# No barrier between an attention stage and a feed-forward stage: one map of SBUF, early loads, last tiles moved into the next stage's steps

## The edit

All tensors get fixed places in one map of SBUF, so that each tensor of stage C lies over named tensors of stage B. `stage_done` is gone; each engine waits for the last users of what its own tensors lie over. SyncE loads `w1q` when the last group's first phase is done, the first transposed rows beside it, and `w2q` when the last attention matmul is done. The pieces of the last three tiles run at the end of the first 30 steps of stage C. The padding rows are stored at the start. The scales no longer go through HBM: TensorE multiplies a broadcast column of `dqcols` with the identity, and ScalarE copies the result to `dqs`, once a group.

```diff
-LAST_SLOT = 24 * NAG + 30
+NSLOT = 24 * NAG
+LADDER_STEPS = 30
...
+    SIZES = {"small": 3616, "win": 32768, "wdx": 32768 + 16640, "wout": 32768,
+             "stream": RS * 4 * SW, "tern": 8192, "mid": 23936, "z": 16640, "ladder": 24576}
...
+    w1q = at("win", "w1q", [128, 8 * DH], F8)
+    w2q = at("wout", "w2q", [128, 32 * H], F8)
+    hact = at("wdx", "hact", [128, RING * GW])
...
+    def wait_stream_done(eng):
+
+        for item in STREAM[-RS:]:
+            wait_used(eng, *item)
+
+    def wait_attention(eng, ph):
+
+        eng.wait_ge(attn_mm, 24 * (NAG - 1) + 8 * (ph + 1))
+
+    def wait_ladder(eng):
+
+        eng.wait_ge(lad_v, LV * NT)
+        eng.wait_ge(lad_a, LA * NT)
+        eng.wait_ge(lad_g, LG * NT)
+        eng.wait_ge(r1_st, 16 * NT)
+        eng.wait_ge(r1q_st, 16 * (NT + 1))
...
-        sp.nop().then_inc(stage_done, 1)
-
-    def sp_group_loads(sp, g):
+    def sp_group_r1q(sp, g):
+
         a0 = g * GW
         if g >= 2:
             sp.wait_ge(m1_mm, NP * (g - 1))
+        sp.wait_ge(r1q_st, 16 * (2 * g + 4))
         for c in range(8):
             sp.dma_start(out=r1qg[g % 2][:, c * RQW:(c + 1) * RQW],
                          in_=r1q_hbm[a0:a0 + RQW, c * 128:(c + 1) * 128],
                          transpose=True).then_inc(r1t_ld[g % 2], 16)
-        if g == 0:
-            sp.wait_ge(dq_st, 16)
-        if g >= 2:
-            sp.wait_ge(h_ev, NP * (g - 1))
-        row = dq_hbm.rearrange("a b -> (a b)")[a0 + 1:a0 + 1 + HW]
-        sp.dma_start(out=dqs[g % 2][:], in_=row.partition_broadcast(128)
-                     ).then_inc(dqs_ld[g % 2], 16)
...
     def sp_stage_c(sp):
-        sp.wait_ge(dq_mv, 1)
-        sp.dma_start(out=dq_hbm[:], in_=dqrow[:]).then_inc(dq_st, 16)
+        for i in range(4):
+            sp.wait_ge(tb_st[i], 16 * NU // 4)
+        wait_attention(sp, 0)
...
             if qd == 0:
-                sp_group_loads(sp, 0)
-        sp_group_loads(sp, 1)
+                wait_stream_done(sp)
+                sp_group_r1q(sp, 0)
+        sp_group_r1q(sp, 1)
+        for i in range(4):
+            sp.wait_ge(tb_st[i], 16 * 2 * NU // 4)
+        wait_attention(sp, 2)
...
             g2 = L - 2
+            if g2 == 0:
+                wait_ladder(sp)
...
+    def pe_dq(pe, g):
+
+        pe.wait_ge(lad_g, LG * (2 * g + 3))
+        if g >= 2:
+            pe.wait_ge(mx_v, 3 * (g - 2) + 1)
+        for t, c0, c1 in ((2 * g, 1, 128), (2 * g + 1, 0, 128), (2 * g + 2, 0, 3)):
+            o = (t - 2 * g) * 128 + c0 - 1
+            mm = pe.matmul(ps_t[:, o:o + c1 - c0],
+                           dqcols[:, t:t + 1].to_broadcast([128, 128]), s_idf[:, c0:c1],
+                           start=True, stop=True)
+        mm.then_inc(dq_mm, 1)
...
     def pe_stage_c(pe):
-        pe.wait_ge(stage_done, 1)
-        pe.transpose(ps_t[0:NT, 0:128], dqcols[:], s_idf[:]).then_inc(dq_tr, 1)
+
+        pe.wait_ge(z_ev, 8 * NAG)
+        pe.wait_ge(gate_sg, 2 * (NPRE + NAG))
+        pe.wait_ge(gate_u, NPRE + NAG)
+        pe.wait_ge(fin_v, 2)
+        pe_dq(pe, 0)
...
+            if tile_piece(NSLOT + i, 0) is not None:
+                pe_transposes(pe, tile_piece(NSLOT + i, 0))
+            if i == 2 * NP:
+                pe.wait_ge(lad_v, LV * NT)
...
+            if p == DQP and L + 1 < NG:
+                pe_dq(pe, L + 1)
             if p == MXP and 0 <= q < NG:
-                if q == 0:
-                    pe.wait_ge(dq_mv, 1)
                 pe.wait_ge(h_max, (NP + 1) * (q + 1))
+                pe.wait_ge(dq_cp, min(L, NG - 1) + 1)
...
     def dve_stage_c(v):
-        v.wait_ge(stage_done, 1)
-        v.memset(mhalf[:], -0.5).then_inc(cw_v, 1)
+        wait_stream_done(v)
+        wait_attention(v, 2)
+        v.wait_ge(t2_cast, 2 * NU)
+        for i in range(4):
+            v.wait_ge(tb_st[i], 16 * 2 * NU // 4)
...
                 dve_o_half(v, k // 2, k % 2)
+            if i < LADDER_STEPS:
+                dve_tile(v, NSLOT + i)
...
+    def act_dq(a, g):
+        a.wait_ge(dq_mm, g + 1)
+        if g >= 2:
+            a.wait_ge(h_ev, NP * (g - 1))
+        a.activation(dqs[g % 2][:], ps_t[:, 0:HW], AF.Copy).then_inc(dq_cp, 1)
+
     def act_stage_c(a):
-        a.wait_ge(stage_done, 1)
-        a.wait_ge(cw_v, 2)
+        wait_stream_done(a)
+        wait_attention(a, 2)
+        a.wait_ge(t2_cast, 2 * NU)
+        a.wait_ge(cw_v, 1)
...
+            if i == 0:
+                act_dq(a, 0)
...
+            if p == DQP + 1 and L + 1 < NG:
+                act_dq(a, L + 1)
+            if i < LADDER_STEPS:
+                act_tile(a, NSLOT + i)
+            if i == LADDER_STEPS:
+
+                wait_ladder(a)
...
-        for slot in range(8, LAST_SLOT):
-            g, r = divmod(slot, 24)
+        for slot in range(8, NSLOT + LADDER_STEPS):
             pool_tile(gp, slot)
```

More of the change, by code:

```diff
@@ L47 @@
 MXP = 4
+DQP = 10
 QUANT_AT = {5: 0, 6: 1, 8: 2, 9: 3, 11: 4, 12: 5, 14: 6, 15: 7}
@@ L168, in build_nc @@
     w2q_hbm = nc.dram_tensor("w2q_hbm", [DH, H], F8, kind="Internal").ap()
-    dq_hbm = nc.dram_tensor("dq_hbm", [NT, 128], F32, kind="Internal").ap()
     r1_hbm = nc.dram_tensor("r1_hbm", [EXT, H], F32, kind="Internal").ap()
@@ L175, in build_nc @@
     st_c = contextlib.ExitStack()
-    def sb(stack, name, shape, dt=F32):
-        return stack.enter_context(nc.sbuf_tensor(name, shape, dt))
     def psum(stack, name, shape):
@@ new lines, in build_nc, with at @@
+    start, fill = {}, {}
+    off = (nc.sbuf_base + 31) // 32 * 32
+    for reg, size in SIZES.items():
+        start[reg] = fill[reg] = off
+        off += size
+    def at(reg, name, shape, dt=F32):
+        size = 4 if dt == F32 else 1 if dt == F8 else 2
+        for n in shape[1:]:
+            size *= n
+        t = nc.alloc_sbuf_tensor_at(name, shape, dt, offset=fill[reg])
+        fill[reg] += (size + 31) // 32 * 32
+        assert fill[reg] <= start[reg] + SIZES[reg], (name, reg)
+        return t
@@ new lines, in build_nc @@
+    s_idf = at("small", "s_idf", [128, 128])
+    s_mean = at("small", "s_mean", [128, 2])
+    dqcols = at("small", "dqcols", [128, NT])
+    s_convw = at("small", "s_convw", [128, 3 * 32])
+    s_convb = at("small", "s_convb", [128, 32])
+    s_cw = at("small", "s_cw", [128, 3 * 32])
+    s_mhalf = at("small", "s_mhalf", [128, 1])
+    acol = [at("small", f"acol{i}", [128, 8]) for i in range(2)]
+    tcl = [at("small", f"tcl{i}", [128, 12]) for i in range(2)]
+    s_qmask = at("small", "s_qmask", [128, NT])
@@ new lines, in build_nc @@
+    s_qm127 = at("small", "s_qm127", [128, NT])
+    s_hsel = at("small", "s_hsel", [GM, 1])
+    s_ones = at("small", "s_ones", [128, 128])
+    s_binc = at("small", "s_binc", [128, 8])
+    s_boutc = at("small", "s_boutc", [128, 8])
+    tacc = at("small", "tacc", [128, 2 * NU])
+    tsum = at("small", "tsum", [128, 2])
+    trec = at("small", "trec", [128, 2])
+    hs0 = at("small", "hs0", [S, 1])
+    bG = at("small", "bG", [GM, 1])
+    bgate = at("small", "bgate", [GM, 1])
+    bbc = at("small", "bbc", [128, 8])
@@ new lines, in build_nc @@
+    bst = [at("small", f"bst{i}", [128, 12]) for i in range(2)]
+    mv = [at("small", f"mv{i}", [128, 2]) for i in range(2)]
+    lc = at("small", "lc", [128, 16])
+    W_hi, W_lo = [], []
+    for reg, n in (("win", "Win"), ("wdx", "WD"), ("wout", "Wout")):
+        W_hi.append(at(reg, n + "_hi", [128, 8 * H], BF16))
+        W_lo.append(at(reg, n + "_lo", [128, 8 * H], BF16))
+    X_hi = [at("wdx", f"X_hi{i}", [128, 8 * AWM], BF16) for i in range(2)]
+    X_lo = [at("wdx", f"X_lo{i}", [128, 8 * AWM], BF16) for i in range(2)]
@@ new lines, in build_nc @@
+    stream = [at("stream", f"stream{i}", [128, SW]) for i in range(RS)]
+    tk = [at("tern", f"tk{i}", [128, 1024], I16) for i in range(2)]
+    tb = [at("tern", f"tb{i}", [128, 1024], F8) for i in range(4)]
+    pB_h = at("mid", "pB_h", [128, 8 * AWM], BF16)
+    pB_l = at("mid", "pB_l", [128, 8 * AWM], BF16)
+    yf = [at("mid", f"yf{i}", [128, AWM]) for i in range(2)]
+    CA = at("mid", "CA", [81, H], BF16)
+    hsA = [at("mid", f"hsA{i}", [81, AWM], BF16) for i in range(2)]
+    gs = [at("mid", f"gs{i}", [GM, 2 * AWM]) for i in range(3)]
@@ new lines, in build_nc @@
+    WG_hi = at("mid", "WG_hi", [128, 8 * GM], BF16)
+    WG_lo = at("mid", "WG_lo", [128, 8 * GM], BF16)
+    bmt = at("mid", "bmt", [128, 8 * S])
+    wigt = at("mid", "wigt", [128, 8 * S])
+    wfgt = at("mid", "wfgt", [128, 8 * S])
+    zS = [at("z", f"zS{i}", [128, 8 * AWM]) for i in range(2)]
+    xtm = at("ladder", "xtm", [128, H])
+    t_s = at("ladder", "t_s", [128, H])
+    ab = at("ladder", "ab", [128, H])
+    q_i = at("ladder", "q_i", [128, H], I16)
+    q_b = at("ladder", "q_b", [128, H], BF16)
@@ L237, in build_nc @@
+    s_gamb = at("ladder", "s_gamb", [128, H])
+    s_betb = at("ladder", "s_betb", [128, H])
     ps_a = psum(st_b, "ps_a", [128, 2048])
@@ L240, in build_nc @@
     st_b.close()
[L243 to L261, removed]
+    for reg in SIZES:
```

(92 more changed lines are left out.)

## The program it belongs to

```python
# x: (4, 4096, 1024); H = 1024, S = 16, D_HIDDEN = 4096
xp = x @ W_in + b_in
Bx = (xp @ W_B + b_B) @ B_mat
ig = sigmoid(xp @ W_ig + b_ig);  fg = sigmoid(xp @ W_fg + b_fg)
h_t = fg_t * h_{t-1} + ig_t * Bx_t                     # scan along the sequence
y = tanh(hs @ C_mat + (xp @ W_D + b_D)) @ W_out + b_out + xp
x = layernorm(x + layernorm(y) * gamma + beta)         # "r1" in the kernel
# act_quant: each row to integers by 127 / max|row|; weight_quant: weights to -1, 0, 1
h = act_quant(x) @ weight_quant(w1).T
h = silu(depthwise_conv1d(h, conv_w, conv_b))          # 3 taps along the sequence
out = layernorm(x + act_quant(h) @ weight_quant(w2).T)
```

## Where the time went without the edit

| what | before |
|---|---|
| time, median of 3 runs | 1293.49 us (1293.44 to 1295.07) |
| profiled execution | 1294.44 us, span of the slowest core 1292.6 us |
| spans of the 8 cores | 1284.2 to 1292.6 us |
| TensorE busy | 1106.4 us (86%) |
| VectorE busy | 858.7 us (66%) |
| ScalarE busy | 739.2 us (57%) |
| GpSimd busy | 231.3 us (18%) |
| mean granted TensorE clock, slowest core | 0.938 |

### Its profile

One profiled execution on the slowest core, in us unless ns is written; L12 is line 12 of the kernel. 1 busy time (PEld: TensorE's weight loads), 2 busy tenths in 40 slices (PEclk: granted clock), 3 DMA queues, 4 the chain that ended last, 5 costly groups with the idle time before them and its releaser, 6 DMA issues.

```text
span 1292.6 us, 25870 instructions; the slowest of 8 cores (1284.2 to 1292.6 us)
## 1 busy us (share of the span) xinstructions
PE 1106.4 (86%) x8427; PEld 840.1 (65%) x8427; DVE 858.7 (66%) x1553; ACT 739.2 (57%) x1171; POOL 231.3 (18%) x392
## 2 busy tenths in 40 slices
PE   2986899999999999999950376889898989898977
PEld 0554688989888888888840254556565656565533
DVE  4126526363647777776545298989797979797940
ACT  4136547576544647473312186868686868686831
POOL 0014001111125445463222000000000000000111
PEclk9989899999999999999985698889898989898989
DMA  8457778878547878674110662000202020201012
GB/s 259 142 181 267 211 227 235 257 219 270 183 138 209 226 209 269 201 260 150 48 58 35 169 160 59 22 8 18 78 18 78 18 78 18 78 18 50 17 65 82
DMA packets 88126, 170.79 MB, mean 132 GB/s; under 512 B 33581, under 2 KB 51681, under 8 KB 87994
## 3 DMA queue, kind: packets, MB, share of 16 engines
q1 hardware_dynamic: 80354, 147.67, 39.0%
q10 hardware_dynamic: 7640, 21.47, 4.8%
HBM read 133.17 MB, written 29.65 MB: 126 GB/s over the span
## 4 chain that ended last, share of the span: by engine, by line
PE 53%; DVE 14%; issue 12%; ACT 10%; DMA 6%; POOL 2%; SPq 1%; DVEq 1%; ACTq 0%; POOLq 0%
PE ps_a L588 12%; PE ps_a L589 12%; PE ps_a L590 12%; PE ps_o L638 6%; PE ps_m L657 4%; DVE hpre L976 4%; ACT sc_a L1253 3%; ACT hq_b L1275 2%; DVE sc_a L957 2%; DMA o_t<-r_hbm 2%; DMA stream<-W_in 2%; DVE sc_a L965 1%; DVE hq_i L1003 1%; PE ps_tr L494 1%; ACT hact L1264 1%
## 5 line engine op out<-in xcount | busy, mean ns | idle before, releaser
L657 PE MATMUL ps_m<-r1qg,w1q 128*128 128x258 bf16 x2048 | 264.5, 286 | 38.0 <-DVE hpre L976 23.3
L657 PEld LDWEIGHTS ps_m<-r1qg,w1q 128*128 128x128 fp8e4 x2048 | 207.2, 102 | 98.0 <-issue 44.9
L638 PE MATMUL ps_o<-w2q,hq_b 128*128 128x512 fp8e4 x1024 | 243.1, 385 | 1.6 <-ACT hq_b L1275 1.6
L1253 ACT ACTIVATE sc_a<-hpre,s_convb,s_cw 128x256 f32<-128x256 f32 x256 | 138.8, 589 | 98.1 <-DVE hpre L976 97.6
L638 PEld LDWEIGHTS ps_o<-w2q,hq_b 128*128 128x128 bf16 x1024 | 101.9, 100 | 106.8 <-issue 10.0
L588 PE MATMUL ps_a<-X_hi,Win_hi 128*128 128x256 bf16 (+1 forms) x512 | 140.2, 274 | 23.3 <-DVE Win_lo L704 23.3
L588 PE MATMUL ps_a<-pB_h,WD_hi 128*128 128x256 bf16 (+1 forms) x512 | 141.4, 276 | 10.3 <-DVE WD_lo L704 10.3
L589 PE MATMUL ps_a<-pB_l,WD_hi 128*128 128x256 bf16 (+1 forms) x512 | 141.7, 277 | 0.0
L588 PE MATMUL ps_a<-X_hi,Wout_hi 128*128 128x256 bf16 (+1 forms) x512 | 139.3, 272 | 2.5 <-DVE Wout_lo L704 1.3
L590 PE MATMUL ps_a<-pB_h,WD_lo 128*128 128x256 bf16 (+1 forms) x512 | 141.2, 276 | 0.0
L589 PE MATMUL ps_a<-X_lo,Win_hi 128*128 128x256 bf16 (+1 forms) x512 | 140.6, 275 | 0.0
(11 more groups left out here) (142 smaller groups left out, 1923.7 us busy)
## 6 DMA issues: line engine op xcount, KB each, us to landing
stream<-w1t_f SPq DMA_DIRECT2D x64, 512.0 KB, 6.9
stream<-w2t_f SPq DMA_DIRECT2D x64, 512.0 KB, 5.5
stream<-xo_fm SPq DMA_DIRECT2D x16, 520.0 KB, 6.0
stream<-xq_fm SPq DMA_DIRECT2D x16, 520.0 KB, 4.8
xtm<-x_tm ACTq DMA_DIRECT2D x16, 512.0 KB
r_hbm<-ab ACTq DMA_DIRECT2D x16, 512.0 KB
o_t<-r_hbm SPq DMA_DIRECT2D x16, 512.0 KB, 3.9
out_tm<-o_t SPq DMA_DIRECT2D x16, 512.0 KB, 2.7
```

Source lines behind the costliest of these rows:

```text
L638: mm = pe.matmul(ps_o[:, nh * 512:(nh + 1) * 512], hq_b[g % 2][:, c * GW + si * 128:c * GW + si * 128 + 128], w2q[:, c * H + nh * 512:c * ...
L657: mm = pe.matmul(ps_m1[n % 2][:, i * 512:i * 512 + HW], w1q[:, c * DH + m * 128:c * DH + m * 128 + 128], r1qg[L % 2][:, c * RQW + 1:c * RQ ...
L1253: a.activation(sc_a[n % 2][:, i * GW:(i + 1) * GW], hpre[n % 2][:, i * HW + 1:i * HW + 1 + GW], AF.Identity, bias=s_convb[:, m:m + 1], sca ...
```

## Timing with the edit

Change in run time: -3.4%.

| what | after |
|---|---|
| time, median of 4 runs | 1250.39 us (1248.5 to 1252.01); before in the same comparison 1293.75 us |
| ratio to before | 0.966, 95% interval 0.9645 to 0.9676 |
| profiled execution | 1252.01 us, span of the slowest core 1250.5 us |
| TensorE, VectorE, ScalarE, GpSimd busy | 1109.9, 856.5, 741.0, 227.2 us |

The kernel is 43.4 us faster; 1257 us were predicted, with 1244 to 1270 us as the range. The engines' busy times barely moved (VectorE 858.7 us before, 856.5 us after): hardly any work went away; time in which the engines waited did.

The account below looks back on a forecast made before the run. VectorE was taken as the limit of the first 30 feed-forward steps; 1293.5 - 67 + 25 + 5 + 2 - 2 = 1256.5 us, predicted as 1257 us, with 1244 to 1270 us to hold 8 times in 10.

Parts of the forecast that it names:

- The gap: Between last attention eviction and first feed-forward matmul: that matmul starts near 663.5 instead of 730.50 us, taking 67 us off.
- The slow start of TensorE: At the first feed-forward matmuls: 7.96 us for 48 matmuls goes away, but VectorE sets the steps, so 2 us credited.
- The price on VectorE: In the first 30 feed-forward steps: VectorE's 26.8 us on three tiles can hardly hide, so 25 us charged.
- Stalls of engines that work in order: In the first 30 steps: tile pieces waiting for GpSimd or a store hold a step back, 5 us charged.
- strongest counter-case: Three tiles' serial chain paid inside steps (46 us), later tile loads 10, scales 16: 1298.5 us; slower given chance 0.02.
- The scales' new way: Once a group: scales, formerly loaded, now cost TensorE and ScalarE a little, 2 us charged in all.

## Afterwards

### Why the prediction was right, and what in its sum was off

The main cause of the 43.4 us is the gap between the two stages, in which no matmul of either stage's main work ran. From the last attention eviction to the first eviction of the feed-forward stage it was 71.5 us (median of the cores) and is 4.3 us: 67.2 us less. Of these, 25.2 us come back in the first two feed-forward groups, which take 127.8 us instead of 102.6 us, because they now carry VectorE's work on the last three tiles.

**The gap, predicted at 67 us: right.** Undoing parts of the change shows what it was made of. With the three tiles in a block ahead of the first step, and early loads kept, the gap is 45.1 us, 40.8 us over the new kernel, and the kernel takes 1264.0 us. With the first loads made to wait for that block as well it is 63.7 us, 18.6 us more, and the kernel takes 1284.0 us. The remaining 7.8 us to the 71.5 us of before were not isolated; in the trace before, the padding's memset and store lie there (0.92 and 5.53 us) and the scales' way to HBM and back. By the profile the first eviction of three cores waited for the scales' load (it came 4.3 to 5.1 us after the first matmul, on the other five cores 3.8 us). With the loads alone late, the gap is 15.8 us and the kernel takes 1260.9 us. So the barrier had put in a row a serial chain of small pieces and loads that need none of their results, except the last tiles' rows, which only the last groups read.

**The slow start of TensorE, credited with 2 us: there, and of that size.** The prediction counted its 67 us up to the first matmul; that stretch lost 65.3 us (67.4 to 2.1 us, medians of the cores). From the first matmul to the first eviction it was 3.8 us and is 2.1 us, 1.7 us less. With the loads alone late, TensorE waits again, its granted clock is 0.51 in the first matmuls, and the 3.8 us are back. The gap of 67.2 us holds both terms, which the prediction put at 69 us together.

**The price on VectorE, predicted at 25 us: right, the closeness in part by luck.** The reason given was that VectorE is the limit of the first steps, so that work put there cannot hide. In the first two groups on core 0 VectorE is busy 122.5 us against 96.7 us before, and idle 5.1 us against 6.2 us. With VectorE's pieces cut from 1,024 to 64 columns the groups lost 15.2 us, and the kernel took 1234.4 us. The agreement of 25 with 25.2 us hides two parts that were not foreseen to be separate: 22.9 us are the pieces, and about 4 us are two convolution taps that take 2.58 us instead of 0.47 us while GpSimd adds a row constant to a tile (the records of neighbouring instructions overlap a little, so that the parts sum to more than the whole). With that addition cut to 8 columns the taps are all under 0.49 us, the two groups are 3.9 us shorter and the kernel took 1244.5 us. In the gap before, the same additions had met another VectorE instruction, the quantizing piece, as the listings of GpSimd and of VectorE in the kernel before show:

```profile
675.43 2.34 POOL L1323 TENSOR_TENSOR xtm<-xtm,s_betb 128x1024 f32<-128x1024 f32 x1
```

```profile
675.65 2.66 DVE L865 TENSOR_SCALAR q_i<-t_s,mv,lc 128x1024 int16<-128x1024 f32 x1 [0.85 <-POOL lc L1367]
...
704.80 0.80 DVE L865 TENSOR_SCALAR q_i<-t_s,mv,lc 4x1024 int16<-4x1024 f32 x1 [0.83 <-POOL lc L1367]
```

It took 2.66 us twice, beginning 0.22 us after GpSimd's addition and ending 0.55 us after it, and 0.80 us where none was under way. So 3.7 of the 26.8 us that the prediction read in the gap were such a hold and not work. That the additions met a VectorE instruction again in the steps, at about the same price, is luck.

**Stalls of engines that work in order, predicted at 5 us: not there.** The pieces are laid out with a step of distance between an engine's piece and the next engine's, and in the steps that distance is long enough: VectorE's idle time did not grow. (The taps that GpSimd's addition held were executing, not waiting in line, and are counted with VectorE's price above.) This is the largest term that made the prediction too high. The same holds for its strongest counter-case, in which the tiles' serial chain is paid in full inside the steps: in a block the chain costs 40.8 us, in the steps the tiles cost 25.2 us.

**The scales' new way, predicted at 2 us: not seen.** With the scales by TensorE but the tiles in a block ahead of the steps, the first two groups take 102.2 us against 102.6 us before. What the copies cost in the other groups was not isolated.

**The later groups: 2.9 us that the prediction did not have, and that stay open.** The fifth to the seventh group take 63.5, 63.9 and 64.1 us instead of 64.7, 65.1 and 64.6 us. The suspicion was that the scales' load had stood in SyncE's order between the stores and the reloads of the output tiles. With that load put back and its result unused, the ratio to the kernel before was 0.9661 against 0.966, so the load is not shown to be the cause. Nor is it the tiles' place or the early loads: in six further kernels, each with a part of the change undone or a tile's piece made narrow, the three groups together take 191.3 to 192.5 us (median of the cores), in the new kernel 191.3 us, before 194.6 us. In the new kernel these groups differ from core to core (62.8 to 64.6 us), before they hardly did (64.4 to 65.3 us); why the steps now meet differently was not found.

So the forecast of 1257 us was 6.6 us too high, its sum of 1256.5 us 6.1 us. The terms above come near that: 5 us of stalls that did not come, 2 us for the scales that are not seen and 2.9 us in later groups make 9.9 us; 1.8 us by which the gap with the slow start lost less than the 69 us, 0.2 us on VectorE's price and 1.5 us by which the first stage happened to end later (660.4 and 661.9 us, medians of the cores) leave 6.4 us. The stretches come from one execution of each kernel, and the end of the first stage alone lies between 659.4 and 661.9 us in the eight kernels, so that agreement to a few tenths is chance.

### What to carry to other kernels

The barrier between these stages cost the sum of everything that happened to stand behind it; ask of each part what it really needs, and whether the next stage can start without it. What was moved into the next stage cost there what the limiting engine was busy with it (25.2 us, not the 40.8 us of its chain), since the pieces were far enough apart: read that engine's busy time in the gap, and check in the trace after that its idle time did not grow. Loads need an early place in the issuing queue: here issuing eight of them one by one took longer than the landing of the last.

### What the runs showed of the hardware

A VectorE instruction that reads two tensors from SBUF was held while GpSimd added two tensors in SBUF: 2.58 us instead of 0.47 us, beginning and ending 0.3 us after GpSimd's. With GpSimd's addition cut to 8 columns no such instruction took longer than 481 ns. The second tap, which met no addition in these groups, kept its 475 ns (at most 480 ns). The Trainium skill, page "SBUF — State Buffer", section "SBUF: two separate sides", describes the ports that VectorE and GpSimd have in common as an exclusive lock that is held for a whole instruction, with the loser blocked, and counts among its users a VectorE instruction with two SBUF inputs against a GpSimd one that reads SBUF. This trace agrees: the tap's 2.58 us ended 0.29 us after the addition had.

SyncE needed about 1.25 us for each transposed load of 384 rows by 128 columns, eight in a row, while the last of them landed 2.6 to 4.2 us after its issue. With the first loads begun only after the last attention matmul, the issuing was the larger part of the 12.5 us ahead of the first matmul.

TensorE had only a few transposes to do in the gap before. Its granted clock was 0.56 there on the slowest core (662 to 708 us) and 0.50 on core 0, close to and at the lower level of 1.2 GHz, and the first 48 matmuls took 7.96 us. In the new kernel TensorE works up to the boundary and on, the granted clock on core 0 is 1.00 from 660 to 664 us, and the first 16 matmuls take 1.79 us. That is worth the 1.7 us between the first matmul and the first eviction; behind it VectorE sets the steps.
